# A fused pre-norm attention and gated feed-forward kernel: its prologue reordered by halves of the first batch's rows

### What is the reference?

```python
# x: (4, 1024, 256) f32, 16 heads of 128, hidden size 704
def attn(x):                      # x is layer-normalized
    q, k, v = x @ W_Q + b_Q, x @ W_K + b_K, x @ W_V + b_V     # per head
    q, k = rotary(q), rotary(k)
    s = where(causal, q @ k.T / sqrt(128), 0)
    m = max(abs(s), axis=-1)
    w = sign(s) * exp(sign(s) * s - m)
    w = w / (sum(abs(w), axis=-1) + 1e-6)
    return (w @ v) @ W_O + b_O    # summed over heads
x = x + attn(layernorm(x))
x = x + down((silu(gate(layernorm(x)))) * up(layernorm(x)))   # weights from integers
```

### What does the change do?

The order of the prologue's work is changed on all engines. The first 512 rows and the last 512 rows of batch 0 are loaded, normalized and transposed apart, and the first two units of K and Q are projected and rotated between the two. Chunks 2 and 3 of the first pair's weights are staged in the buffer `acc`, which is not yet in use, and no longer wait for the ring. V of units 0 and 1 is projected after the second half is transposed; the scores of tiles 0 and 1 come ahead of V of units 2 and 3. A small `Exp` is added in ScalarE's list after the second `Sqrt` and the copies of the second half. Nothing after the prologue is edited.

```diff
+def w_staged(n, ring):
+    if WS_RING <= n < W_CHUNKS:
+        return acc[:, 2 * (n - WS_RING):2 * (n - WS_RING) + 2, :].rearrange("p t d -> p (t d)")
+    return w_stage[:, ring, :]
 # DMA issue (SyncE)
-sp.dma_start(xn[:, :, :], x[0, :, :].rearrange("(t p) d -> p t d", p=P)).then_inc(x_in, 16)
+sp.dma_start(*first_rows(0)).then_inc(x_first, 16)
+for n in range(WS_RING):
+    first_load(n)
 sp.dma_start(id_sb[:, :], ident).then_inc(ident_in, 16)
+first_load(WS_RING)
 load_biases(0, 0)
-for chunk in range(WS_RING):
-    load_weights(chunk, 0, chunk, chunk)
+sp.dma_start(*first_rows(1)).then_inc(x_in, 16)
 for dst, src in ((cos_t[:, :], rope_cos), (sin_t[:, :], rope_sin), (bo_sb[:, :], bo),
...
+first_load(WS_RING + 1)
 load_biases(1, 1)
-for n in range(WS_RING, W_CHUNKS + 1):
-    first_load(n)
+first_load(W_CHUNKS)
 # TensorE
-norm_transposes(0, range(2 * KD), xn, LN1_BANKS)
-pe.wait_ge(lt_lo, 2 * KD + TP_RING)
+norm_transposes(0, range(KD), xn, LN1_BANKS)
+pe.wait_ge(lt_lo, KD + TP_RING)
 wait_qkv(0, 0, False)
 for c in range(2):
     project_qk(c, 0, 0, c, first_qk_bank(c))
+norm_transposes(0, range(KD, 2 * KD), xn, LN1_BANKS)
+pe.wait_ge(lt_lo, 2 * KD + TP_RING)
 for unit in range(2):
     project_v(unit, 0, unit, first_v_bank(unit))
 for c in range(2, 4):
     project_qk(c, 0, 0, c, first_qk_bank(c))
+for tile in range(2):
+    pe.wait_ge(raw_ready, 2 * tile + 1)
+    scores(tile, 0)
 for unit in range(2, 4):
     pe.wait_ge(vraw_ready, unit - 1)
     project_v(unit, 0, unit, first_v_bank(unit))
-for tile in range(2):
-    pe.wait_ge(raw_ready, 2 * tile + 2)
-    scores(tile, 0)
 # ScalarE
-for half in range(2):
-    norm_root(half, half)
+norm_root(0, 0)
 first_weights(0)
-norm_high(0, range(0, 2), LN1_BANKS)
-for n in range(1, W_CHUNKS - 1):
-    first_weights(n)
+first_weights(1)
+norm_high(0, (0,), LN1_BANKS)
+first_weights(2)
+norm_high(0, (1,), LN1_BANKS)
+norm_root(1, 1)
 norm_high(0, range(2, 4), LN1_BANKS)
+act.wait_ge(ident_in, 16)
+nc.scalar.activation(early_exp[:, :], id_sb[:, 0:2], ACT.Exp)
 first_weights(W_CHUNKS - 1)
 act.wait_ge(const_in, 16 * CONSTS)
 for c in range(2):
-    v_high(c, 0, c, mb)
     qk_high(c, c, 0)
+v_high(0, 0, 0, mb)
 for tile in range(2):
     signs(tile, 0)
+v_high(1, 0, 1, mb)
+qk_high(2, 2, 0)
 v_high(2, 0, 2, mb)
-qk_high(2, 2, 0)
 qk_high(3, 3, 0)
 v_high(3, 0, 3, mb)
 # VectorE
-dve.wait_ge(x_in, 16)
-for half in range(2):
-    norm_stats(half, half, half_of(xn, half))
-for half in range(2):
-    norm_scale(half, half, half_of(xn, half), half_of(xn, half))
-first_weights(0)
-norm_low(0, range(0, 2), LN1_BANKS)
-for n in range(1, W_CHUNKS - 1):
-    first_weights(n)
-norm_low(0, range(2, 4), LN1_BANKS)
-dve.wait_ge(const_in, 16 * CONSTS)
+dve.wait_ge(x_first, 16)
+norm_stats(0, 0, half_of(xn, 0))
+norm_scale(0, 0, half_of(xn, 0), half_of(xn, 0))
+first_weights(0)
+first_weights(1)
+norm_low(0, (0,), LN1_BANKS)
+first_weights(2)
+norm_low(0, (1,), LN1_BANKS)
+dve.wait_ge(x_in, 16)
+norm_stats(1, 1, half_of(xn, 1))
+dve.wait_ge(const_in, 16 * CONSTS)
 dve.wait_ge(bias_in[0], 16)
 first_rotate_parts(0)
 first_rotate_parts(1)
+norm_scale(1, 1, half_of(xn, 1), half_of(xn, 1))
+norm_low(0, range(2, 4), LN1_BANKS)
 first_v_bias(0)
 first_rotate_parts(2)
 first_weights(W_CHUNKS - 1)
 first_v_low(0)
+first_rotate_parts(3)
+maxima(0, 0)
+negate(0, 0)
 first_v_bias(1)
-first_rotate_parts(3)
 first_v_low(1)
 first_v_bias(2)
 first_v_low(2)
 first_v_bias(3)
-maxima(0, 0)
-negate(0, 0)
 first_v_low(3)
```

More of the change, by code:

```diff
@@ L193, in build @@
         eps_sb = sb("eps_sb", [P, 2])
+        early_exp = sb("early_exp", [P, 2])
         rinv = sb("rinv", [P, 2 * TILES])
@@ L241, in build @@
         bias_in = [sem(f"bias_in{k}") for k in range(2)]
+        x_first = sem("x_first")
         x_in = sem("x_in")
+        ws_first = [sem(f"ws_first{k}") for k in range(2)]
         acc_in = [sem(f"acc_in{p}") for p in range(4)]
@@ L386, in load_weights @@
                 at, size = W_CHUNK * chunk, W_CHUNK
-                sp.wait_ge(ws_lo, n + 1)
+                first = WS_RING <= n < W_CHUNKS
+                if not first:
+                    sp.wait_ge(ws_lo, n + 1)
                 src = w_attn[m:m + 1, :, at:at + size] if isinstance(m, int) else w_attn[bass.ds(m, 1), :, at:at + size]
                 take_waits(sp)
-                sp.dma_start(w_stage[:, ring, :], src.rearrange("a p n -> (a p) n")).then_inc(ws_in[ring], 16)
+                sp.dma_start(w_staged(n, ring), src.rearrange("a p n -> (a p) n"))\
+                    .then_inc(ws_first[ring] if first else ws_in[ring], 16)
             def one(tensor, m):
@@ L414, in load_biases, with first_rows @@
                 sp.dma_start(bias_sb[:, ring, :], src.rearrange("a p n -> (a p) n")).then_inc(bias_in[ring], 16)
-            sp.dma_start(xn[:, :, :], x[0, :, :].rearrange("(t p) d -> p t d", p=P)).then_inc(x_in, 16)
+            def first_rows(half):
+                return xn[:, 4 * half:4 * half + 4, :], x[0, HALF * half:HALF * (half + 1), :].rearrange("(t p) d -> p t d", p=P)
+            sp.dma_start(*first_rows(0)).then_inc(x_first, 16)
+            for n in range(WS_RING):
+                first_load(n)
             sp.dma_start(id_sb[:, :], ident).then_inc(ident_in, 16)
+            first_load(WS_RING)
             load_biases(0, 0)
-            for chunk in range(WS_RING):
-                load_weights(chunk, 0, chunk, chunk)
+            sp.dma_start(*first_rows(1)).then_inc(x_in, 16)
             for dst, src in ((cos_t[:, :], rope_cos), (sin_t[:, :], rope_sin), (bo_sb[:, :], bo),
@@ L861, in weights_high @@
             def weights_high(n, loads, pair_ring, chunk, ring):
-                act.wait_ge(ws_in[ring], loads * 16)
-                copy(w_target(pair_ring, chunk, 0), w_stage[:, ring, :]).then_inc(ws_hi, 1)
+                if WS_RING <= n < W_CHUNKS:
+                    act.wait_ge(ws_first[ring], 16)
+                else:
+                    act.wait_ge(ws_in[ring], 16 * (loads if n < WS_RING else loads - 1))
+                copy(w_target(pair_ring, chunk, 0), w_staged(n, ring)).then_inc(ws_hi, 1)
             def first_weights(n):
@@ L1162, in weights_low @@
                 dve.wait_ge(ws_hi, n + 1)
-                low(w_target(pair_ring, chunk, 1), w_stage[:, ring, :], w_target(pair_ring, chunk, 0)).then_inc(ws_lo, 1)
+                low(w_target(pair_ring, chunk, 1), w_staged(n, ring), w_target(pair_ring, chunk, 0)).then_inc(ws_lo, 1)
             def first_weights(n):
```

### What did one profiled run look like?

How to read it: one execution, slowest core, us unless ns; L and a number is a source line. 1 busy time by engine, 2 the same in 40 slices (tenths; PEclk the granted TensorE clock), 3 DMA queues, 4 the chain that set the end, 5 groups by cost and what they waited for, 6 DMA issues and landing times.

```text
span 2140.6 us, 42707 instructions
## 1 busy us (share of the span) xinstructions
PE 2070.0 (97%) x14032; PEld 1887.6 (88%) x14032; DVE 1754.7 (82%) x4646; ACT 1737.7 (81%) x4029; POOL 1613.2 (75%) x1845
## 2 busy tenths in 40 slices
PE   4999999999999999999999999999999999999998
PEld 3888888888999999998998999989989899988887
DVE  5888888888888888888888888888888888876643
ACT  3988898888888888988889888888888889884332
POOL 2887888878887888887888888878887788872332
PEclk9999999999999999999999999999999999999999
DMA  5333233232422222222322222224222222221000
GB/s 174 112 99 93 90 97 102 76 88 81 125 82 78 77 77 82 77 82 79 103 77 67 82 82 78 77 79 134 81 50 78 74 72 77 50 62 50 21 21 30
DMA packets 76826, 172.14 MB, mean 80 GB/s; under 512 B 11456, under 2 KB 28224, under 8 KB 72512
## 3 DMA queue, kind: packets, MB, share of 16 engines
q1 hardware_dynamic: 76608, 169.43, 27.4%
HBM read 78.16 MB, written 24.12 MB: 48 GB/s over the span
## 4 chain that ended last, share of the span: by engine, by line
PE 78%; DVE 7%; POOL 5%; ACT 5%; issue 3%; DMA 2%; SPq 0%; DVEq 0%; ACTq 0%; POOLq 0%
PE sc L584 28%; PE zp L584 21%; PE mb L584 13%; PE tp L646 9%; PE tp L584 3%; PE zp L662 2%; DMA swp<-raw 2%; DVE e_sb L1173 1%; POOL swp L1391 1%; POOL e_sb L1403 1%; ACT sg L872 1%; POOL qk L1396 1%; DVE acc L1196 1%; DVE raw L1142 1%; DVE part L1144 1%
## 5 line engine op out<-in xcount | busy, mean ns | idle before, releaser
L1403 POOL TENSOR_TENSOR e_sb<-e_sb,sg 128x128 f32<-128x128 f32 (+7 forms) x512 | 666.7, 1302 | 144.2 <-ACT e_sb L878 144.2
L584 PE MATMUL sc<-qk 128*128 128x256 f32 (+2 forms) x2304 | 542.8, 362 | 13.0 <-POOL qk L1396 6.7
L584 PEld LDWEIGHTS sc<-qk 128*128 128x128 f32 x2304 | 374.1, 190 | 55.7 <-DVE neg_max L1179 10.5
L878 ACT ACTIVATE e_sb<-e_sb,neg_max 128x128 f32<-128x128 f32 (+7 forms) x512 | 400.7, 783 | 25.6 <-DVE neg_max L1179 25.3
L584 PE MATMUL zp<-wt,v_sb 128*128 128x256 f32 x3072 | 411.7, 284 | 7.4 <-DVE acc L1196 7.3
L584 PEld LDWEIGHTS zp<-wt,v_sb 128*128 128x128 f32 x3072 | 394.7, 191 | 21.2 <-issue 11.0
L1173 DVE CUSTOM_DVE_ANT_0 e_sb<-sc,sg 128x128 f32<-128x128 f32 (+7 forms) x512 | 383.9, 750 | 22.3 <-POOL sg L1384 21.3
L584 PE MATMUL mb<-xt,wqkv 128*128 128x512 f32 x1512 | 398.6, 399 | 1.7 <-DVE part L1144 1.1
L844 ACT ACTIVATE wt<-tp 128x128 fp32r<-128x128 f32 (+2 forms) x768 | 337.7, 458 | 52.8 <-PE tp L646 52.6
L1029 DVE TENSOR_TENSOR wt<-tp,wt 128x128 fp32r<-128x128 f32 (+2 forms) x768 | 364.7, 503 | 16.8 <-ACT wt L844 16.3
L1384 POOL TENSOR_TENSOR sg<-sg,mask_sb 128x128 bf16<-128x128 bf16 x512 | 226.0, 441 | 186.8 <-ACT sg L872 181.6
(11 more groups left out here) (98 smaller groups left out, 2858.0 us busy)
## 6 DMA issues: line engine op xcount, KB each, us to landing
swp<-raw SPq DMA_DIRECT2D x512, 128.0 KB, 2.3
wqkv<-wqkv_kept SPq DMA_DIRECT2D x24, 1536.0 KB, 6.9
wqkv_kept<-wqkv SPq DMA_DIRECT2D x8, 1536.0 KB, 5.1
wo<-wo_kept SPq DMA_DIRECT2D x24, 512.0 KB, 3.3
w_stage<-w_attn SPq DMA_DIRECT2D x32, 256.0 KB, 3.1
bias_sb<-biases SPq DMA_DIRECT2D x32, 130.0 KB, 2.3
xn<-x SPq DMA_DIRECT2D x4, 1024.0 KB, 6.1
wo_kept<-wo SPq DMA_DIRECT2D x8, 512.0 KB, 6.5
```

The source lines that it names most:

```text
L584: last = nc.tensor.matmul(dst, stat[a], mov[c], start=start and n == 0, stop=stop and n == 2, skip_group_check=not check)
L878: nc.scalar.activation(e, e, ACT.Exp, bias=neg_max[:, tile % TILES:tile % TILES + 1]).then_inc(exp_ready, 1)
L1403: nc.gpsimd.tensor_tensor(e, e, sg_tile(tile), ALU.mult).then_inc(w_ready, 1)
```

### What were the times without the change?

| | before |
|---|---|
| time, median of 3 runs | 2142.61 us (2139.95 to 2146.88) |
| profiled execution | 2142.54 us, span 2140.6 us |
| TensorE (PE) busy | 2070.0 us, 97% |
| VectorE (DVE) busy | 1754.7 us, 82% |
| ScalarE (ACT) busy | 1737.7 us, 81% |
| GpSimd (POOL) busy | 1613.2 us, 75% |
| chain that ended last | PE 78%, DVE 7%, POOL 5%, ACT 5%, issue 3%, DMA 2% |

### What happened to the run time?

The kernel needs nearly the same time, 0.22% less.

The changed kernel takes 2138.8 us (median of 12 runs, 2136.05 to 2140.97) against 2144.26 us before (12 runs beside them, 2139.6 to 2148.05). The ratio is 0.9978 with a 95% interval from 0.9969 to 0.9987: it is faster by 2.8 to 6.6 us, 4.7 us at the middle of the interval (each is one less the ratio, times 2144.26). The two medians lie 5.5 us apart, inside that interval.

The account below looks back on a forecast made before the run. The prediction took TensorE to set the pace from about 55 us and a chain of waits before that. Gains of 6.5 us at the first slots plus 1 us of table load took 2142.6 to 2135.1 us, range 2130.5 to 2140.

Parts of the forecast that it names:

- the prologue's gain arrives at the end: From about 55 us on TensorE is nearly always busy, so time saved in the prologue should reach the end unchanged.
- First projection near 12.3 us: Prologue start: fewer first rows, later statistics and scaling, and staging without the ring save about 8 us from 20.30.
- the load of half the rows: First load of the prologue: of its 5.67 us about 1.7 us saved, since part is latency and other loads share engines.
- V of unit 0 near 22.5 us, 4 us early: After the first rotations: the second half's scaling, transposes and splits now precede V, leaving only some 4 us of lead.
- the low clock recurs without gain or loss: Prologue: the stretch at a granted clock of 0.52 comes again after the same kind of idle time, costing nothing extra.
- its main way to a smaller gain: VectorE and crowded early loads eat the gain before the first slots and the low-clock stretch grows, for 2144 us.
- Scores of tile 0 near 29, first maxima near 32.5 us: Scores, at 38.98 us before, come straight behind second-half K and Q; maxima follow GpSimd's second-half rotation.
- Projection of the first slot near 37 us: End of the prologue's chain: the first slots' projection, at 43.52 us before, starts 6.5 us early.
- VectorE nearly full: Between the first maxima and the first slots' projection, VectorE was taken to have almost no idle time.
- The table load, about 1 us: The exponential's table load of 1.28 us moves off the chain into an idle stretch, giving about 1 us more.
- The border: Whole kernel: the small gain lies close to 0.3%; chances 0.58 faster by more, 0.39 within, 0.03 slower by more.

### Why was the prediction right in its direction and its reason, and too large?

**The outcome and its cause.** The prediction was a gain of 7.5 us, to 2135.1, in a range of 2130.5 to 2140; measured were 4.7 us (2.8 to 6.6) and 2138.8. The kernel became faster because its prologue ends earlier, and by less than forecast because most of the early lead is lost before the first slots, above all to TensorE's lower clock. The five transposes of tile 4, from which on TensorE is busy nearly all of the time, start at 59.59 us with the change, and at 60.63 and 63.63 us in two traces of the kernel before: 1.0 or 4.0 us earlier. The lead at the first projection was 7.3 us (12.97 against 20.30).

**That the prologue's gain arrives at the end: right, within the scatter.** From those transposes to the last instruction, six of eight traces (of the two kernels and of variants of them that differ in the prologue alone) took 2074.8 to 2075.9 us, whatever their prologue. The other two took 2080.0 and 2081.3; of that a stretch at a low granted clock near 1905 us is 1.5 us in each, and the remainder lies in other stalls. The first trace of before was one of those two, and its prologue was the shorter of the two seen. So that pair of traces alone puts the gain in the wrong place: 1.0 us in the prologue and 5.1 after it. One stall has two clear outcomes: a swap transfer behind a store of 2 MB of weights held the chain for 6.61 and 6.60 us in the two traces of before, and was not on the chain of the change, where GpSimd's add behind it came 1.5 us earlier against the transposes (67.75 instead of 69.29 us after them). It is not a gain of the new order as such, since the same swap held the chain again, for 6.38 and 6.37 us, in two variants of the changed kernel (without the Exp, and with V unit 1 ahead of the first maxima). What decides it stays open.

**First projection near 12.3 us: nearly right.** It came at 12.97; the load of half the rows took 1.5 us less (4.15 against 5.67 us), where 1.7 was put.

**V of unit 0 near 22.5 us, 4 us early: wrong, it came at 25.08, 1.5 us early.** Of the 2.6 us that it was late, 0.7 are those of the first projection and 1.05 those of the second half's scaling, which took 2.43 us for four instructions instead of the 1.38 that its row of before has. One of the four took 1.44 us, beside GpSimd's add of 1.26 us at 19.91, and the other three took 0.40 to 0.41. In all five traces of the new order exactly one of the four is so slow (1.32 to 1.44 us), the one beside an add; in the trace of before no add of GpSimd lies beside the scalings. That the two collide is read from the rows; no run took the adds away. The Trainium skill's page "SBUF — State Buffer", section "Who interferes with whom", says that a tensor_scalar in its two-port mode and a GpSimd instruction take turns on a port pair, and that the second to start blocks for the whole of the first. The trace agrees in kind, with one instruction longer by 1.03 us than its neighbours, but by its records the stretched scaling starts 0.03 us before the add, so the order is not borne out here, and no row tells the mode.

**That the low clock recurs without gain or loss: wrong, and the step that cost the most.** In the first 60 us the change spent about 20 us at the lower level, the two traces of before about 7 and 14. The new order leaves TensorE idle from 17.68 to 21.70 us, between the first projections and the second half's transposes. It then runs at a granted 0.50 (1.2 GHz) from 20 to 30 us, and V of units 0 and 1 took 2.93 and 2.46 us instead of 1.70 and 1.44. With 28 matmuls whose results nobody reads put into its idle times the clock stayed at 1.00 from 20 to 40 us, V of unit 0 took 1.70 us, the rotation of unit 2 came 2.0 us earlier (29.90 against 31.90), the transposes of tile 4 came 1.9 us earlier (57.72 against 59.59), and the kernel took 2135.4 us, 3.4 less than the change alone in another session. Its ratio to before, 0.9949 (0.9931 to 0.9967), is a gain of 7.1 to 14.8 us, which holds the 7.5 us forecast: the low clock is enough to account for what was missing. The prediction did name a low stretch longer by several microseconds as its main way to a smaller gain. The Trainium skill's page "TensorE: Matmul & The Clock Gate", section "Part 1: The HAM clock gate", says that the throttled state is the default and that activity releases it. The trace agrees: 0.50 from 20 to 30 us behind the idle 4 us, and 1.00 there where the 28 matmuls stood in the gaps.

**Scores of tile 0 near 29, first maxima near 32.5 us: late by what came before.** They came at 33.06 and 37.50.

**Projection of the first slot near 37 us: wrong, it came at 43.91, no earlier than the 43.52 us in the first trace of before (46.95 in the second).** The prediction saw VectorE nearly full. In fact it waited, in turns, and was busy 2.60 of the 5 us from 35 to 40. The change put V unit 1 behind the first maxima, which wait for a swap and a GpSimd add, and from there bias, copy and split of units 1 and 2 and the bias of unit 3 ran one after another, 37.91 to 43.87 us. Moving unit 1 ahead of the maxima brought the projection forward by 1.98 us where the clock was kept (42.39 to 40.41), and by 0.57 where it was not.

**The table load, about 1 us: about right in the traces, not to be told apart in the times.** With the early Exp alone in the kernel before, the stretch that holds the load, from the first slot's projection to the transposes of tile 4, shrank to 16.03 us from 17.11 and 16.68, but the time was 0.9998 of before (0.9988 to 1.0007). The change without the Exp took 0.9991 of before (0.9979 to 1.0002), and its stretch was 18.28 us against 15.68 with it, with the clock low in another place. How the 4.7 us divide between the new order and the Exp stays open. The Trainium skill's page "ScalarE: Activation LUTs", section "What ACT_TABLE_LOAD costs", states about 1283 ns for the load and about 1380 ns of drain with it. The trace agrees on the load, 1.28 us, and has no such drain on the chain: where the load lay there, the next activation began within 0.02 us of its end.

**The border.** The prediction gave a chance of 0.58 to a gain over 0.3% and 0.39 to one within it. The gain is 0.22%, so the less likely of the two came.

### What carries over to other kernels?

When work is split so that its first part starts early, look for what the waiting engine does in the gap: here TensorE, idle for 4 us, came back at half clock, and 28 matmuls into unused banks, in that gap and two later ones, were worth 3.4 us. When a step moves forward in an in-order list, check what now stands behind it: the maxima's wait for a transfer held up a bias whose input, V of unit 1, had been ready for 7 us (30.48 to 37.91). And before a prologue is judged by one pair of traces, take the kernel before twice: the end of its own prologue differed by 3.0 us.

### What did the runs show of the hardware that was not expected?

The first projection's twelve matmuls took from 4.69 to 5.49 us in the eight traces, where twelve of the same shape took 2.91 us later, as at 29.52 us in the kernel before. The granted clock read 1.00 in all of these stretches, so early in a trace that row did not show how fast TensorE was.

One VectorE split of V took 1.39 us where the split of the unit before it took 0.70 (at 41.62 and 39.36 us in the change); the slow one began inside a GpSimd add that ran from 41.17 to 42.45 us.

A transfer of one weight chunk of 256 KB held the chain for 2.94 us at 48.19 us with the clock kept, and for 4.92 us at 42.49 us when V unit 1 was ahead as well. DMA moved 306 GB/s from 40 to 45 us in the latter, so the earlier chunk falls among the stores and loads that are under way then; no run took those away.
